# A four-layer hybrid forward pass on one core: attention's preparation with unscaled queries and keys, one-pass shift sums, the first tokens projected at the end of the filter layer, and loads by halves

## The edit

Queries and keys are projected, squared and normed without the row scale; the epsilon of their norm is scaled by the row's variance instead (`nudge`). The values get the row scale on GpSimd when they are copied to VA, and the scale is worked out for all 16 tiles at once, later. `heads_of`, QQ and QK become bf16, with QQ and QK tiles of their own, and the sums of q*q are issued for both chunks ahead of those of q*k. Squares of chunks 2 and 3 are summed earlier in VectorE's order. In layer B, TensorE projects the first four tiles between the last two `output` chunks. Each stack is loaded in two halves of 512 tokens, with a semaphore for each.

```diff
+        HT_READ = (1, 2, 3 + TPC, 4 + TPC)
+        def pe_qkv(pe, banks, base, t):
+            pe.wait_ge(psum_read, base + HT_READ[t // TPC])
+            k = banks.take()
+            pe.matmul(PS[:, k, 0:3 * D], HT[:, t * P:(t + 1) * P], fw[:, 0:3 * D], ...).then_inc(psum_full, 1)
+
+        def q_k_squares(v, link, base, c):
+            tc = slice(c * TPC, (c + 1) * TPC)
+            link(v.tensor_scalar(nudge[:, tc], mv[:, tc, 1], F_EPS * (1.0 + F_EPS), F_EPS * F_EPS * LN_EPS,
+                                 ALU.mult, ALU.add))
+            v.wait_ge(psum_read, base + QKV_READ[c])
+            link(v.tensor_reduce(qst[:, tc], to, AX.X, ALU.add))
+            v.scalar_tensor_tensor(out=qst[:, tc], in0=qst[:, tc], scalar=1.0 / HD, in1=bcast(nudge[:, tc], 2, 2 * H),
+                                   op0=ALU.mult, op1=ALU.add).then_inc(to_act, 1)
...
 b_tensor:
-            for c in range(NCH // B, NCH):
-                output(c)
+            output(NCH - 2)
+            for t in range(TPC):
+                pe_qkv(pe, banks, FIRST_RESULT[nth + 1], t)
+            output(NCH - 1)
 b_vector:
             add(NCH - 3)
             stats(NCH - 3)
-            dve_scales(v, link, ans, 0)
             b_unbind(v, link, NCH - 1)
-            for c in (NCH - 2, NCH - 1):
-                add(c)
-                stats(c)
+            add(NCH - 2)
+            stats(NCH - 2)
+            q_k_squares(v, link, FIRST_RESULT[nth + 1], 0)
+            add(NCH - 1)
+            stats(NCH - 1)
 f_sync, loads:
-                    sp.dma_start(QS[it % 2][row:row + QROWS], ...)
+                for qc, loaded in ((0, stack_loaded), (1, tail_loaded)):
+                    ...
+                        sp.dma_start(QS[it % 2][row:row + QROWS, :, at], ...).then_inc(loaded[it % 2], 16)
 f_gpsimd, values:
-                pool.tensor_copy(VA..., src...)
+                pool.tensor_tensor(VA..., src..., bcast(bcast(rrms...)), ALU.mult)
 f_tensor:
-                for c in chunks:
-                    for terms in (QQ[c], QK[c]):
+                for terms in (QQ, QK):
+                    for c in chunks:
 f_scalar:
-            for _ in range(2):
-                act_sqrt(act, ask, stat[:, 0:TB])
-            act_ht(act, reads, range(NCH // B, NCH))
             for t in range(TILES):
-                if t % TB == 0:
-                    act.wait_ge(scale_ready, rep * B + t // TB + 1)
+                if t == TPC:
+                    act_ht(act, reads, range(NCH // B, NCH))
                 k = reads.next()
-                act.activation(QKS[:, t, :], PS[:, k, 0:2 * D], ACT.Square, scale=scale)
-                act.activation(QKV[:, t, :], PS[:, k, 0:3 * D], ACT.Copy, scale=scale).then_inc(psum_read, 1)
+                act.activation(QKS[:, t, :], PS[:, k, 0:2 * D], ACT.Square)
+                act.activation(QKV[:, t, :], PS[:, k, 0:3 * D], ACT.Copy).then_inc(psum_read, 1)
...
             high(0)
+            act_sqrt(act, ask, stat[:])
             high(1)
+            chunk_root(3)
             mid(0)
             mid(1)
             roots(0)
             roots(1)
-            chunk_root(2)
-            chunk_root(3)
 f_vector:
             q_k_normed(0)
             q_k_squares(1)
+            (stat = variance + LN_EPS)
+            q_k_squares(2)
             q_k_normed(1)
+            (rstd, variance of the normed row, reciprocal of chunk 2's roots)
             rest(0)
             products(0)
+            q_k_squares(3)
             rest(1)
             products(1)
             thirds(0)
             shifts(0)
             thirds(1)
             shifts(1)
-            q_k_squares(2)
-            q_k_squares(3)
-            q_k_normed(2)
+            q_k_scaled(2)
+            (rrms)
             q_k_normed(3)
```

More of the change, by code:

```diff
@@ L218, in hybrid_kernel @@
             frows = sb("frows", [P, NG], at=sw, side="right")
-            heads_of = sb("heads_of", [P, H], at=sw, side="right")
+            heads_of = sb("heads_of", [P, H], BF16, at=sw, side="right")
             fqc = sb("fqc", [P, 1], at=sw, side="right")
@@ L224, in hybrid_kernel @@
             with ExitStack() as sB:
-                QF = [sb(f"QF{i}", [P, 3, 2, CH], at=sB) for i in range(3)]
+                QF = {i: sb(f"QF{i}", [P, 3, 2, CH], at=sB) for i in (1, 2, 0)}
                 KV = [sb(f"KV{i}", [P, 4, CH], at=sB) for i in range(2)]
@@ L234, in hybrid_kernel @@
                 PX = [sb(f"PX{i}", [P, 2, CH], at=sF) for i in range(PDEPTH)]
-                QQ = [PX[c][:, 0] for c in range(NCH)]
-                QK = [PX[c][:, 1] for c in range(NCH)]
                 DEN = sb("DEN", [P, CH], at=sF)
@@ L245, in hybrid_kernel @@
                     RR = sb("RR", [H, 2, CH], at=f0)
+                    QQ = sb("QQ", [P, NCH, CH], BF16, at=f0)
+                    QK = sb("QK", [P, NCH, CH], BF16, at=f0)
+                    nudge = sb("nudge", [P, TILES], at=f0)
                     QP = [sb(f"QP{i}", [P, 2, NT], BF16, at=f0) for i in range(3)]
@@ L331, in hybrid_kernel @@
         scale_ready = sem("scale_ready")
+        q_k_ready = sem("q_k_ready")
         parts_ready = sem("parts_ready")
@@ L334, in hybrid_kernel @@
         stack_loaded = [sem(f"stack_loaded{i}") for i in range(B)]
+        tail_loaded = [sem(f"tail_loaded{i}") for i in range(B)]
         v_ready = sem("v_ready")
@@ L402, in dve_norm @@
                 last.then_inc(normed, 1)
[L404 to L419, removed]
         def dve_stats(v, link, tiles):
@@ L453, in pe_transpose_x @@
             last.then_inc(psum_full, 1)
+        HT_READ = (1, 2, 3 + TPC, 4 + TPC)
+        QKV_READ = [2 + TPC] + [NCH + TPC * (c + 1) for c in range(1, NCH)]
+        def pe_qkv(pe, banks, base, t):
+            pe.wait_ge(psum_read, base + HT_READ[t // TPC])
+            k = banks.take()
+            pe.matmul(PS[:, k, 0:3 * D], HT[:, t * P:(t + 1) * P], fw[:, 0:3 * D], start=True,
+                      stop=True).then_inc(psum_full, 1)
+        def q_k_squares(v, link, base, c):
[3 more added lines that the diff above has]
+            v.wait_ge(psum_read, base + QKV_READ[c])
+            to = QKS[:, tc].rearrange("p t (n d) -> p t n d", d=HD)
+            link(v.tensor_reduce(qst[:, tc], to, AX.X, ALU.add))
+            v.scalar_tensor_tensor(out=qst[:, tc], in0=qst[:, tc], scalar=1.0 / HD, in1=bcast(nudge[:, tc], 2, 2 * H),
+                                   op0=ALU.mult, op1=ALU.add).then_inc(to_act, 1)
         def act_ht(act, reads, chunks=range(NCH), at=None):
@@ L891, in a_vector @@
             v.nop().then_inc(x_ready, 1)
[L892 to L897, removed]
+            for b in range(B):
+                dve_stats(v, link, range(b * TB, (b + 1) * TB))
         def solve(eng, link, z, width, room, done):
@@ L1215, in loads @@
                 b, g = divmod(it, NG)
-                ts = slice(b * S, (b + 1) * S)
                 if it >= 2:
@@ L1220, in loads @@
                     sp.wait_ge(parts_stored, PARTS * (rep * B + b + 1))
[L1221 to L1228, removed]
+                for qc, loaded in ((0, stack_loaded), (1, tail_loaded)):
+                    at = slice(qc * CH, (qc + 1) * CH)
+                    ts = slice(b * S + qc * CH, b * S + (qc + 1) * CH)
+                    for side in range(2):
+                        row = SIDE * side
+                        mine = slice(g * GH + side, (g + 1) * GH, 2)
+                        sp.dma_start(QS[it % 2][row:row + QROWS, :, at],
+                                     qs_d[mine, :, ts].rearrange("h r t -> r h t")).then_inc(loaded[it % 2], 16)
+                        sp.dma_start(KS[it % 2][row:row + QROWS - 1, :, at],
+                                     ks_d[mine, 0:QROWS - 1, ts].rearrange("h r t -> r h t")
+                                     ).then_inc(loaded[it % 2], 16)
             stores(0)
             loads(0)
-            sp.wait_ge(stack_loaded[0], LOADS * (rep * NG + 1))
+            sp.wait_ge(tail_loaded[0], LOADS * (rep * NG + 1))
             loads(1)
@@ L1262, in values @@
                 src = QKV[:, b * TB:(b + 1) * TB, 2 * D + g * (GH * HD):2 * D + (g + 1) * (GH * HD)]
-                pool.tensor_copy(VA[it % 2][:, :, :, HD * g:HD * (g + 1)],
-                                 src.rearrange("p t (h d) -> p t h d", d=HD)).then_inc(v_ready, 1)
+                pool.tensor_tensor(VA[it % 2][:, :, :, HD * g:HD * (g + 1)], src.rearrange("p t (h d) -> p t h d", d=HD),
+                                   bcast(bcast(rrms[:, b * TB:(b + 1) * TB], 2, GH), 3, HD), ALU.mult).then_inc(v_ready, 1)
+            pool.wait_ge(scale_ready, rep + 1)
             values(0)
@@ L1280, in f_tensor @@
             if nth > 1:
-                base -= NCH // B
+                base -= NCH // B + TPC
             assert base == FIRST_RESULT[nth]
@@ L1287, in f_tensor @@
                 banks.all_read()
-                for g in range(NCH):
-                    pe.wait_ge(x_raw, g // (NCH // B) + 1)
+                pe.wait_ge(x_raw, 1)
```

(102 more changed lines are left out.)

## The program it belongs to

```python
def _layernorm(x, eps=1e-05):
    m = mean(x); v = var(x)
    return (x - m) / sqrt(v + eps)

def ffn(x, ...):                       # x is the layer norm of the layer's input
    h = _rms(x, n1_w)                  # EPS = 1.19e-07
    q = _rms(heads(h @ wq.T), qn_w)    # 16 heads of 8 features
    k = _rms(heads(h @ wk.T), kn_w)
    v = heads(h @ wv.T)
    scores = q @ k.T * HD ** (-0.5)
    attn = softmax(where(causal, scores, -inf))
    ...
```

## Where the time went without the edit

| what | value |
|---|---|
| time, median of 3 runs | 1163.97 us (1163.61 to 1165.27) |
| profiled execution, its own time | 1165.51 us |
| span of the profile | 1163.6 us |
| VectorE busy | 831.3 us (71%) |
| TensorE busy | 688.6 us (59%) |
| ScalarE busy | 534.9 us (46%) |
| GpSimd busy | 322.0 us (28%) |
| mean granted TensorE clock | 0.781 |
| chain that ended last | VectorE 44%, TensorE 26%, ScalarE 16%, issue 11% |

### One profiled run, no edit

The page is one execution under the profiler, slowest core; times in us unless marked ns, Lnnn a source line. Parts: engine busy times, 40 slices in busy tenths (PEclk is TensorE's granted clock), DMA queues, the critical chain, the costliest instruction groups (busy, mean ns, idle before and its releaser), DMA issues.

```text
span 1163.6 us, 11905 instructions
## 1 busy us (share of the span) xinstructions
PE 688.6 (59%) x4016; PEld 329.8 (28%) x4016; DVE 831.3 (71%) x1483; ACT 534.9 (46%) x884; POOL 322.0 (28%) x290
## 2 busy tenths in 40 slices
PE   4992004000005017598997899873175989978997
PEld 1451004000004014122222565521151222235655
DVE  5899998888889986786576722379967865767212
ACT  2415004333330006499996332252065999963331
POOL 1050651000005203057555000007800576540000
PEclk9985555555555558799999799986577999997999
DMA  3250058400000020622120000000006221200001
GB/s 94 67 151 0 3 119 178 115 12 18 14 5 19 0 36 0 214 88 54 30 56 1 1 1 1 1 0 1 0 0 214 89 56 29 55 1 1 1 1 37
DMA packets 30261, 51.29 MB, mean 44 GB/s; under 512 B 4345, under 2 KB 13817, under 8 KB 29177
## 3 DMA queue, kind: packets, MB, share of 16 engines
q1 hardware_dynamic: 29432, 49.75, 15.9%
q10 hardware_dynamic: 768, 0.79, 0.4%
HBM read 21.02 MB, written 16.92 MB: 33 GB/s over the span
## 4 chain that ended last, share of the span: by engine, by line
DVE 44%; PE 26%; ACT 16%; issue 11%; DMA 1%; POOL 1%; ACTq 1%; SPq 0%; POOLq 0%; DVEq 0%
ACT PX L1517 11%; PE PS L1393 6%; PE PS L1371 5%; PE PS L1413 4%; DVE D L838 3%; DVE S L842 3%; DVE P L839 3%; DVE P L835 3%; PE PS L1352 3%; DVE mag L1072 2%; DVE RP L857 2%; DVE PRR L856 2%; PE PS L1318 1%; DVE CUM L1087 1%; PE PS L1334 1%
## 5 line engine op out<-in xcount | busy, mean ns | idle before, releaser
L1517 ACT ACTIVATE PX<-PS 128x1024 f32<-128x1024 f32 (+1 forms) x320 | 268.1, 1021 | 6.8 <-PE PS L1334 6.6
L1276 POOL TENSOR_TENSOR PX<-PX,maskf 128x256 f32<-128x256 f32 (+1 forms) x192 | 175.7, 942 | 153.9 <-ACT PX L1517 153.5
L1352 PE MATMUL PS<-PX,VA 128*32 128x512 f32 (+3 forms) x1536 | 166.0, 503 | 22.7 <-POOL PX L1276 14.6
L1715 DVE SCALAR_TENSOR_TENSOR X<-PS,wts,X 128x96 f32<-128x96 f32 x128 | 38.4, 316 | 118.2 <-PE PS L1413 103.9
L1334 PE MATMUL PS<-QS,KS 64*128 64x512 bf16 (+3 forms) x768 | 105.2, 332 | 8.4 <-ACT PX L1517 6.1
L1652 DVE RECIPROCAL DEN<-DEN 128x512 f32<-128x512 f32 x32 | 107.3, 3353 | 1.1
L606 PE MATMUL PS<-fw,ones 128*128 128x384 f32 x2 | 1.6, 926 | 160.1 <-DVE fw L1541 160.1
L713 ACT ACTIVATE P<-S,AC 128x16 f32<-128x16 f32 x128 | 41.2, 322 | 114.4 <-DVE S L842 114.4
L982 POOL TENSOR_TENSOR PRQ<-PA,LQK 128x2048 f32<-128x2048 f32 (+7 forms) x8 | 20.8, 2613 | 200.5 <-DMA WS<-S 183.3
L1371 PE MATMUL PS<-HT,fw 128*128 128x512 f32 x144 | 72.4, 648 | 2.3 <-ACT HT L460 1.4
L1334 PEld LDWEIGHTS PS<-QS,KS 64*128 64x128 bf16 x768 | 29.8, 93 | 146.2 <-ACT PX L1517 110.4
(11 more groups left out here) (274 smaller groups left out, 1548.2 us busy)
## 6 DMA issues: line engine op xcount, KB each, us to landing
QS<-qs_d SPq DMA_DIRECT2D x32, 196.0 KB
qs_d<-QP SPq DMA_DIRECT2D x24, 256.0 KB, 3.7
ks_d<-QP SPq DMA_DIRECT2D x24, 256.0 KB, 3.9
KS<-ks_d SPq DMA_DIRECT2D x32, 192.0 KB
K<-LQK SPq DMA_DIRECT2D x16, 256.0 KB
W<-WS SPq DMA_DIRECT2D x16, 256.0 KB, 4.4
qkv_d<-CY SPq DMA_DIRECT2D x3, 1024.0 KB, 4.0
LQK<-qkv_d SPq DMA_DIRECT2D x8, 256.0 KB, 4.8
```

The lines of the kernel that those rows point to most:

```text
L1276: pool.tensor_tensor(block, block, bcast(maskf[:], 1, 2 * halves), ALU.mult).then_inc(probs_masked, 1)
L1352: last = pe.matmul(PS[32 * h:32 * h + 32, SCORES_BANKS + qc, c0:CH], VA[b][:, kt, h, :], px[:, i % 2, at:at + CH - c0], start=(kt == 0), s ...
L1517: act.activation(tile(PX[u % PDEPTH][:]), tile(PS[:, k:k + 2, :]), ACT.Exp).then_inc(probs_ready, 1)
```

## A guess before measuring

Nothing overlaps attention at both fronts of F, so shortening the chain from raw input to first score shortens the kernel: about 11 us plus 9 us, together 20, less 2 given back, makes 1146 us, range 1138 to 1154.

## Measured

The edit saved 1.6% of the run time.

The kernel after takes 1146.53 us (median of four, 1145.31 to 1147.47), the one before beside it 1163.9 us. The ratio is 0.9842, with a 95% interval of 0.9829 to 0.9854: about 18 us faster.

The account below looks back on a forecast made before the run.

Parts of the forecast that it names:

- 20 us for the fronts: Both stretches before attention's first score: about 11 us gained in the first, 9 us in the second, together 20 us.
- 2 us given back: Inside attention: 2 us lost to the values' multiplication on GpSimd and to more, smaller loads.
- read the first projected tile at 444.2, 6 us earlier: First front: without waiting for the row scale, ScalarE reads the first tile near 444.2 instead of 450.12.
- VectorE get through the first sequence 4 us earlier: First front: 6 us earlier first read, less 1.1 for two HT copies and about 1 for chunk 3's root.
- Sums of squares for the second sequence: First front, VectorE: squares, scalings and a reciprocal, 3.6 us, moved earlier into waits; row scale gives 0.4 back: 3.2 us.
- The shift sums in bf16 with those of q*q ahead: First front: eight shift sums of 5.20 us shrink to 1 us behind the last product, about 4 us gained.
- The first half stacks of queries and keys land near 480, just in time: First front: half stacks land near 480, in time for a first score near 481 instead of 492.34.
- the last inverse transform of the filter layer perhaps 2 us later: Second front: four fp32 projections (1.3 us each) stand ahead; VectorE drops about 2 us; transform no earlier, perhaps 2 us later.
- 2.5 us gained from the four tiles projected ahead of it: Second front: four of sixteen tiles are read before 857.88, when reading began; 2.5 us gained there.
- The strongest rival: Inside attention: half loads and GpSimd's multiplication cost 1.5 us per head group, 24 us, giving 1168 us; slower overall 0.03.

## Looking back

### Why the prediction was right in its total and wrong in several of its terms

The main cause of the gain, the largest single part of it, is the projection read without the row scale. Left out of the kernel before alone, it gave a ratio of 0.9889, some 13 of the 18 us (10 to 16 by its interval), and shortened the two fronts of the attention layers by 10.95 us of their 23.9. Of these, 6.1 us are the scale operand itself: with a constant in its place, and no wait, the fronts were 3.12 and 3.01 us longer again. Both were measured in the order of the kernel before; no run put the scale back into the kernel after. The prediction said 1146 us and 1146.53 us was measured, but that it came so close is luck, as two errors cancel: it had 20 us for the fronts (23.9 measured) and 2 us given back (5.6 measured).

- The forecast let ScalarE read the first projected tile at 444.2, 6 us earlier, and VectorE get through the first sequence 4 us earlier. The tile was read at 443.24. The forecast saw the wait and not the operand: each tile's two reads took 0.37 + 0.47 us with it and 0.28 + 0.38 us without, so that the sixteen tiles pass ScalarE faster too. This is the term that was mis-sized: VectorE came to the second sequence's normed rows 38.6 us after layer A's last additions before and 29.1 us after, 9.5 us earlier, where the forecast's terms make 7.6 (4, and 3.6 for squares moved ahead). The Trainium skill, ScalarE: Activation LUTs, in the section on what ACT_TABLE_LOAD costs, states that each pointer operand of 128x1 adds about 93 ns to an activation; the traces agree, with 0.09 us.
- Sums of squares for the second sequence (chunks 2 and 3), moved ahead into VectorE's waits: forecast 3.2 us a front. Wrong: with them put back the fronts grew by 0.44 and 0.17 us. The largest waits of the trace before were those of VectorE on ScalarE's roots and on the fp32 sums. The other parts of the change took these away (from 12.7 us to 1.2 us in the first front, and 2.1 us with the squares put back), so the moved work found none to fill.
- The shift sums in bf16 with those of q*q ahead: forecast 4 us a front, 1 us being left behind the last product. Right in size: in the second sequence they ended 5.3 us behind it before and 0.8 us after. (The 5.20 us that the forecast starts from are four sums, not eight; the profile lists each fp32 sum as two records.) But most of this goes with the order: fp32 sums in the new order ended 2.4 us behind it, and the first exponential came only 1.3 us later with them. And 0.74 and 1.28 us of that came back at the start of attention, into which TensorE went at the higher clock behind the fp32 sums. The time of that kernel was the same.
- The first half stacks of queries and keys land near 480, just in time. They landed at 478.88, and the last shifts, which the first score also needs, ended at 478.43: about 0.5 us was lost on them. With whole stacks the fronts were 1.6 us longer, but most of it came back too (0.93 and 1.45 us).
- Front 2: the last inverse transform of the filter layer perhaps 2 us later, and 2.5 us gained from the four tiles projected ahead of it. The transform came at 842.41; before, it came at 849.53, and layer B was 9.41 us ahead by then, which makes 2.3 us later. It ended only 0.5 us later, as it took 1.95 us instead of 3.78: the granted clock was 1.00 behind the projections, 0.50 before. The tiles were worth 1.04 us.
- Given back, 2 us, for the values' multiplication on GpSimd and for the smaller loads. GpSimd's part was of that size (2.3 us were lost inside the two attentions, and 2.1 us came back when the values were copied, without the row scale); the loads cost nothing there. Missed were 2.1 us (0.77 + 1.29) at the two starts of attention, at a granted clock of 0.50, and 1.8 us between the first attention and layer B; the end was 0.6 us shorter, within its scatter.

The strongest rival, 1.5 us lost in each of the 16 head groups, is refuted: a group lost about 0.17 us (1.18 us over seven groups).

What stays open: beyond the unscaled reads the fronts are 5.7 and 7.2 us shorter, and the parts undone one at a time (bf16, the squares' place, the half loads and, in the second front, the early tiles) account for 3.3 and 4.2 us of that. The sums of q*q ahead of q*k, and the placing of roots, were not tried by themselves. The order of the sums would fit the rest of 2.5 and 3.0 us: by the trace it is worth 5.3 less 2.4, some 2.9 us, in the first front. That is a reading and not shown by a run. The 1.8 us in the middle isn't settled either: TensorE stands at 0.50 for the whole of 627.44 to 637.44, 5 to 15 us behind the last reciprocal of the first attention, where the kernel before was at 0.61 and then 0.50 in the same place. With the values copied the middle was 1.04 us shorter again, so part of it goes with GpSimd's multiplication, by a way that isn't known.

### What to carry to other kernels

A factor that cancels later is worth leaving out even where its wait could be hidden: the operand that applies it costs at every read, and on the engine that sets the stretch this adds up. Before work is moved "into a wait", ask whether the rest of the same change takes that wait away; two remedies for one wait don't add. And look at TensorE's clock where the gained time ends: here the cheaper sums let attention begin 1.3 us sooner, but at a granted clock of 0.50 instead of 1.00, and 0.7 and 1.3 us were lost again behind its beginning.

### What the runs showed of the hardware

- A per-partition scale operand on a ScalarE activation costs 0.09 us. Back to back it was 0.37 against 0.28 us at 256 elements a partition, and 0.47 against 0.38 us at 384; the length of a single read in the timeline differs as much, 0.47 against 0.38 us at 256 elements.
- GpSimd took 617 ns to multiply 128x256 fp32 values by a broadcast row scale and 402 ns to copy them. Nearly all of the difference shows in the time: six such multiplications stand between the second and the sixteenth reciprocal, 1.3 us, and 1.1 us came back there with copies. The masks stand behind them, and TensorE waits for the masks.
- A product of VectorE on 128x1024 fp32 took 1.54 us beside GpSimd's multiplications and 1.22 us just behind its copies, in both fronts.
- TensorE's granted clock was 1.00 when attention began behind 4.54 us of fp32 sums; behind bf16 sums it was 0.50, and stayed so for 7.5 us. Of the 1.3 us that the cheaper sums saved, 0.74 and 1.28 us were lost again.
- Behind four fp32 projections (5.03 us at a granted clock of 0.51) the inverse transform ran at 1.00 and took 1.95 us; without them it ran at 0.50 and took 3.78 us.
- Halving the loads into twice as many transfers (64 of 98 KB instead of 32 of 196 KB for QS) changed nothing inside attention, 120.77 against 120.68 us.
